# Filling rows of a token dispatch: stored behind the last counts, 128 per expert instead of 640

### Which function is being tuned?

```python
def _L0_ffn_ref(x, gate_w, gate_b, w1, w2, w3):
    logits = jnp.einsum('bsd,de->bse', x, gate_w) + gate_b          # 16 experts
    probs = jax.nn.softmax(logits, axis=-1)
    top_probs, top_idx = jax.lax.top_k(probs, 2)                    # two experts per token
    ...
    hidden = jax.nn.silu(h1) * h2                                   # h1 = x w1, h2 = x w2, per expert
    expert_out = jnp.einsum('bseh,eho->bseo', hidden, w3)
    return jnp.einsum('bseo,bse->bso', expert_out, dispatch)
x = x + _L0_gnn_ref(adj, _layernorm(x, axis=-1), L0_gnn_W, L0_gnn_b)
x = x + _L0_ffn_ref(_layernorm(x, axis=-1), ...)
```

### Which lines change?

The counts are copied for the filling after the last half batch is routed, so 128 rows per expert are enough. SyncE stores twelve experts' rows ahead of the rows of tile 32 (`SAFE`) and waits there for all sixteen; ScalarE issues the other four at steps 14 to 17. GpSimd no longer waits for them.

```diff
-    TAIL_ROWS = CH + P
+    FILL_ACT = range(NE - 4, NE)
...
+        def fill_up(eng, e):
+
+            eng.wait_ge(s_filled_at, 1)
+            eng.wait_ge(s_numbered, 1)
+            row = eng.value_load(cnt_fill[0:1, e:e + 1], min_val=0, max_val=NE * REGION - P)
+            eng.dma_start(dispatched[ds(row, P), :], fill[:, e, :]).then_inc(s_filled, 16)
...
-            def fill_up():
-
-                for e in range(NE):
-                    row = sp.value_load(cnt_fill[0:1, e:e + 1], min_val=0, max_val=NE * REGION - TAIL_ROWS)
-                    sp.dma_start(dispatched[ds(row, TAIL_ROWS), :].rearrange("(i p) c -> p i c", p=P),
-                                 fill[:, e:e + 1, :].broadcast_to([P, TAIL_ROWS // P, PW])).then_inc(s_filled, 16)
...
             load_rows(UN - 1)
-            sp.wait_ge(s_filled_at, 1)
-            sp.wait_ge(s_numbered, 1)
-            fill_up()
             for j in range(UN, PAIR_TILES):
                 if j == SAFE:
+                    for e in range(NE):
+                        if e not in FILL_ACT:
+                            fill_up(sp, e)
+                    sp.wait_ge(s_filled, NE * 16)
                     sp.wait_ge(s_scat, 2 * TILES * 16)
...
                 if j == SEND_AT:
-                    pool.wait_ge(s_filled, NE * 16)
                     scatter(B - 1, range(CT, NB), B + 1, NCHUNK)
...
                     evac_x2(NCHUNK - 1)
+                if j - (RANKD_AT + 2) in range(len(FILL_ACT)):
+                    fill_up(act, FILL_ACT[j - (RANKD_AT + 2)])
...
                             route_second(b, b, range(CT), RC * b + RC_A, b + 1)
-                            dve.tensor_copy(cnt_fill[:, :], taken[:, B, :]).then_inc(s_filled_at, 1)
...
                     route_second(B - 1, B, range(CT, NB), RC * B + RC_A, B + 1)
+                    dve.tensor_copy(cnt_fill[:, :], taken[:, B + 1, :]).then_inc(s_filled_at, 1)
```

More of the change, by code:

```diff
@@ L75, in build @@
     FILL = NE * P
-    TAIL_ROWS = CH + P
+    FILL_ACT = range(NE - 4, NE)
     BLOCKS = REGION // P
-    assert TOKENS + TAIL_ROWS + FILL <= REGION and TAIL_ROWS % P == 0 and BLOCKS == 128
+    assert TOKENS + P + FILL <= REGION and BLOCKS == 128
     x_rows = x.rearrange("b n c -> (b n) c")
```

### What did one profiled run look like?

One profiled execution on the slowest core, in us unless ns is written; L12 is line 12 of the kernel. 1 busy time (PEld: TensorE's weight loads), 2 busy tenths in 40 slices (PEclk: granted clock), 3 DMA queues, 4 the chain that ended last, 5 costly groups with the idle time before them and its releaser, 6 DMA issues.

```text
span 1298.0 us, 24404 instructions
## 1 busy us (share of the span) xinstructions
PE 1231.3 (95%) x6928; PEld 707.6 (55%) x6928; DVE 1087.8 (84%) x2096; ACT 956.3 (74%) x1028; POOL 907.5 (70%) x806
## 2 busy tenths in 40 slices
PE   1999999999999999999999999999999985999994
PEld 0444454445444544445444544444445475999994
DVE  7989897989798989898989898989888764556876
ACT  2796978798869886987799688968896652555553
POOL 1678566776777677757775778677758654777665
PEclk9999999999999999999999999999999998999998
DMA  8634333433333424433433343334243495336754
GB/s 232 143 83 130 83 100 77 129 104 94 91 110 105 117 72 116 117 97 79 131 102 91 96 124 91 91 96 123 59 112 121 120 168 114 92 98 175 205 167 147
DMA packets 181187, 149.35 MB, mean 115 GB/s; under 512 B 85218, under 2 KB 159332, under 8 KB 181092
## 3 DMA queue, kind: packets, MB, share of 16 engines
q1 hardware_dynamic: 146752, 92.16, 28.8%
q0 software_dynamic: 25088, 51.50, 14.0%
q10 hardware_dynamic: 9252, 4.67, 1.3%
HBM read 97.80 MB, written 33.67 MB: 101 GB/s over the span
## 4 chain that ended last, share of the span: by engine, by line
PE 57%; DVE 16%; issue 13%; ACT 4%; SPq 3%; POOL 3%; DMA 2%; DVEq 1%; POOLq 0%; ACTq 0%
PE slot L1286 40%; PE slot L1385 9%; DVE onehot L874 5%; PE rk_ps L1394 4%; DVE agg L884 2%; ACT onehot L623 2%; POOL dispatched L561 2%; DVE shared L776 1%; SPq L464 1%; ACT xs L637 1%; POOL near L550 1%; PE slot L1369 1%; DVE shared L788 1%; DMA xin<-in_x 1%; DVE stats L838 1%
## 5 line engine op out<-in xcount | busy, mean ns | idle before, releaser
L1286 PE MATMUL slot<-onehot,xparts 128*128 128x512 f16 x4352 | 956.2, 380 | 29.9 <-DVE onehot L874 27.8
L550 POOL DMA_INDIRECT near<-feat,nb_row x512 | 595.9, 1164 | 260.5 <-issue 154.9
L1286 PEld LDWEIGHTS slot<-onehot,xparts 128*128 128x128 f16 x4352 | 424.8, 98 | 528.8 <-issue 37.2
L623 ACT ACTIVATE onehot<-onehot,one 128x2048 f16<-128x2048 f16 x190 | 368.8, 1989 | 0.0
L615 ACT ACTIVATE onehot<-rank_t,slot_bias 128x2048 f16<-128x2048 f16 x96 | 186.7, 1992 | 94.7 <-PE slot L1286 94.7
L884 DVE TENSOR_TENSOR agg<-slot,agg 128x512 f32<-128x512 f32 x256 | 174.6, 682 | 61.1 <-PE slot L1286 57.0
L615 ACT ACTIVATE onehot<-shared,slot_bias 128x2048 f16<-128x2048 f16 x94 | 182.7, 1991 | 49.7 <-PE slot L1286 41.1
L599 POOL DMA_INDIRECT pair_rows<-onehot x144 | 154.2, 1071 | 58.1 <-issue 49.8
L561 POOL DMA_INDIRECT dispatched<-pay,pos_i x128 | 152.5, 1191 | 59.6 <-issue 38.1
L1385 PE MATMUL slot<-onehot,xs 128*128 128x128 f32 x1152 | 156.0, 279 | 6.8 <-DVE xs L1098 5.1
L783 DVE TENSOR_TENSOR_SCAN shared<-shared,rk_ps 128x1024 f16<-128x1024 f16 x64 | 146.3, 2286 | 2.2
(11 more groups left out here) (151 smaller groups left out, 791.5 us busy)
## 6 DMA issues: line engine op xcount, KB each, us to landing
adj_in<-in_adj SPq DMA_DIRECT2D x64, 512.0 KB, 4.3
onehot<-dispatched SPq DMA_DIRECT2D x144, 64.5 KB, 1.9
near<-feat,nb_row POOLq DMA_INDIRECT x512, 2.5
near<-pair_rows SPq DMA_DIRECT2D x14, 512.0 KB, 5.0
dispatched<-fill SPq DMA_DIRECT2D x16, 322.5 KB, 9.2
xin<-in_x SPq DMA_DIRECT2D x8, 512.0 KB
feat<-xs SPq DMA_DIRECT2D x8, 512.0 KB, 4.2
shared<-in_L_ffn_w SPq DMA_DIRECT2D x2, 2048.0 KB, 12.8
```

Of the source, the lines that this page charges most:

```text
L550: pool.indirect_dma_start(out=near[:, i, c, :], out_offset=None, in_=feat[:, :], in_offset=bass.IndirectOffsetOnAxis(ap=nb_row[:, h, i, c: ...
L623: last = act.activation(part, part, ACT.Relu, bias=one[:, 0:1], scale=-1.0)
L1286: last = pe.matmul(bank[r][:, :], xparts[:, h, j, part_, :], onehot[:, r, j * CH:(j + 1) * CH], start=(j == 0 and part_ == 0), stop=(j == ...
```

### How fast was the old version?

| what | value |
|---|---|
| time, median of 3 runs (lowest to highest) | 1302.95 us (1302.51 to 1303.99) |
| time of the profiled execution | 1299.75 us |
| its span in the profile | 1298.0 us |
| granted TensorE clock, mean | 0.991 of full speed |
| TensorE matmul busy | 1231.3 us (95%) |
| VectorE, ScalarE, GpSimd busy | 1087.8, 956.3, 907.5 us |
| stores of filling rows | 16 of 322.5 KB, 9.2 us from issue to landing |

### Faster or slower?

Change in run time: -0.25%.

The changed kernel takes 1300.37 us (median of 20 runs, 1299.44 to 1303.25); the kernel before, beside it, 1303.66 us (20 runs, 1302.46 to 1308.34). The ratio is 0.9975, 95% interval 0.9969 to 0.9981: 3.3 us less.

A forecast was written before the change was run, and what follows sets the result against it. TensorE was taken to bound the stage at about 1.45 us per tile while rows arrive. 2.2 us gained at tile 32, less 1.7 us restart, plus perhaps 1 us: about 1.5 us gained, 1301.5 us, range 1297 to 1305.

The forecast's parts named there:

- The most likely case: Whole kernel: time within 0.2% of before, chance 0.54; faster by over 0.2% had 0.34, slower by over 0.2% had 0.12.
- The path to tile 32: GpSimd's scatters, then twelve fills on SyncE, then the rows of tile 32, landed at 1109.5 us.
- The price of a store: On SyncE: a fill takes as much as a row load of the same size, 1.10 us, so twelve take 13.2 us.
- The other side that was named: Each SyncE fill takes 1.5 us, 4.8 us more in all, ending near 1306 us; slower by over 0.2% had chance 0.12.
- The idle time of 9 us: TensorE asks for the rows of tile 32 near 1100.5 us, they land at 1109.5: it idles about 9 us.
- The restart, 1.7 us: TensorE's restart from idle, now behind tile 32, costs about 1.7 us again: two tiles in 4.65 us against 2.9.
- Less disturbance of the first turn, perhaps 1 us: Smaller fills disturb the first turn's register loads less, worth perhaps 1 us.
- ScalarE's four stores cost nothing: The four fills on ScalarE's queue fall ahead of the idle time at tile 32 and cost nothing.
- the old kernel's side of the sum: Tile 32 was transposed at 1111.70 us before; against rows landing at 1109.5 us that leaves 2.2 us.

### Why was the prediction right, and where its size was off?

The main cause of the outcome: SyncE still issues the filling stores in a row ahead of rows that TensorE needs, so TensorE still idles, 10.7 and 12.3 us in two traces ahead of tile 32 (the first tile loaded behind the stores now) instead of 11.0, 15.3 and 13.4 us in three traces ahead of tile 16 (the first behind them before). What is left of the gain is 3.3 us (1303.66 to 1300.37 us, ratio 0.9975, 0.9969 to 0.9981). With the same twelve stores issued four tiles earlier, in a time when SyncE waits anyway, the kernel took 1287.26 us: the 13.1 us between are the price of the idle time that is left and of the slow restart behind it.

- *Forecast: 1301.5 us, 1.5 us gained, by a new idle time at tile 32 that gives back most of what the old one cost.* The mechanism was right, and the time lay within the range of 1297 to 1305 us. The most likely case was put at a change within 0.2%; the gain was 0.25%.
- *The path to tile 32.* It was forecast step by step: scatters of the last half batch done near 1084 us, the scatter of tile 15 landed near 1091, last store issued near 1104.6, rows of tile 32 landed at 1109.5. The trace has 1083.2, 1089.6, 1104.3 and 1108.65.
- *The price of a store, 1.1 us taken over from the row loads.* From start to start it was 1.16 us for most stores, 1.21 us in the mean of one trace and 1.35 us in that of another. The other side that was named, 1.5 us per store and 1306 us, did not come. With four stores more on SyncE the kernel took 1304.55 us, 4.2 us more by the medians and 3.4 us by the ratios to the runs of before beside each, so a store cost 0.85 to 1.05 us of the kernel's time.
- *The idle time of 9 us.* It was 10.72 us: the rows came 0.9 us earlier than forecast, but TensorE asked for them 2.5 us earlier, at 1097.97 us and not at 1100.5. The forecast had tile 16 transposed near 1073.5 us, though the old time less the old idle time is 1083.51 - 10.99 = 1072.52; it was transposed at 1071.26.
- *The restart, 1.7 us.* It cost 2.6 us: two tiles in 5.50 us against 2.9. The granted clock there was 0.51, the level of 1.2 GHz; with the idle time gone it stayed at 1.00. But the restart differs from execution to execution: over three tiles it cost 1.8, 1.5 and 2.9 us in the three traces of before and 2.6 and 2.1 us in the two of the changed kernel, so a difference of 0.9 us between one trace of each shows nothing of the change. The Trainium skill lists in "TensorE: Matmul & The Clock Gate", Part 1, an idle state of the clock at 1.2 GHz and a busy state at 2.4 GHz. The trace agrees: the granted clock was 1.00 from 1072 to 1096 us, where TensorE was busy, 0.51 behind the idle time, and 1.00 again from 1114.19 us on.
- *Less disturbance of the first turn, perhaps 1 us.* It is hardly there: the tiles 0 to 12 took 26.97, 26.62 and 27.20 us in three traces of before and 26.50 and 26.48 us in two of the changed kernel, 0.4 us on the average.
- *ScalarE's four stores cost nothing.* So it was: from tile 13 to tile 17 TensorE took 7.58 us with them and 7.57 us with all sixteen on SyncE. Without them the gain is gone: with sixteen on SyncE the ratio to before was 1.0001 (0.9991 to 1.0010).

The step that was mis-sized is the old kernel's side of the sum, "tile 32 was transposed at 1111.70 us". It holds the old idle time of 10.99 us from one execution, of 1299.75 us, faster than any of 20 others of that kernel. Two more traces, of 1302.41 and 1303.69 us, have 15.29 and 13.43 us.

So the forecast's 1301.5 us is in part luck. With the sizes that this first trace and the first trace of the changed kernel have, 3.0 us earlier at tile 32 less 2.6 us for the restart, the sum is 0.4 us and not 1.5 (tile 34 is transposed at 1114.19 us, against 1114.60 before), and the two spans are equal, 1298.0 us. The gain of 3.3 us shows only against usual executions of the old kernel. The stretch from the first transpose to the last product of tile 31 took 75.78, 79.70 and 78.46 us in the three traces of before and 75.96 and 77.05 us in the two of the changed kernel: 1.5 us less in the mean of all five, 2.6 us less without the fast first one. That this makes up most of the 3.3 us is likely, but five traces that differ by 1 to 4 us among themselves don't show it.

Where the old idle time varies can be read: the issue of the sixteen large stores took 29.82, 32.72 and 33.20 us, and the rows of tile 16 landed 7.22, 8.71 and 6.37 us after their own issue. Together that is 4.4 and 2.5 us more than in the first trace, and the idle time was 4.3 and 2.4 us longer. What holds up the later stores is not shown. While they were issued, the mean busy share of the DMA engines was 1.1 to 1.2, as the profile counts it, in all three traces; while SyncE issued the changed kernel's small stores, it was 0.36. That the large stores pile up before busy DMA engines fits this, but no run varied it alone.

### What carries over to other kernels?

A store that an engine issues ahead of a load that something waits for becomes time of that load: here four more stores ahead of the rows made the kernel 4.2 us slower. Count the issues (here 1.16 to 1.35 us each) and the wait for the last landing, and put the stores where the issuing engine waits anyway; here that was worth 13.1 us. Moving such a block out of one idle time is worth only the difference to the next one; look for the next row that stands behind it. And before a gain of a few us is worked out from an idle time, read it in more than one trace.

### What was not expected of the hardware?

A store of 322.5 KB is not issued at a constant price: in one trace of before, the first six were issued in about 0.4 us by SyncE, the last nine in 1.3 to 3.0 us, and a row load of 64.5 KB issued behind the sixteen landed after 8.71 us instead of 1.9. With 64.5 KB per store all twelve issues took 0.33 to 0.37 us in one trace of the changed kernel; in the other, eleven did and one took 1.29 us. ScalarE issued such a store in 0.34 to 0.40 us, and TensorE was no later for it (7.58 us over four tiles with the four stores, 7.57 us without).
